# Row maxima of a query tile: one head's two key halves through ScalarE and one fused VectorE read

### Which function is being tuned?

```python
    scores = jnp.einsum('bhqd,bhkd->bhqk', q, k) / np.float32(np.sqrt(d))   # 16 heads, d = 8
    p = jax.nn.softmax(scores, axis=-1)
    o = jnp.einsum('bhqk,bhkd->bhqd', p, v)
    o = o.transpose(0, 2, 1, 3).reshape(b, t, m)
    return o @ wo.T + bo
```

### Which lines change?

In the full attention a query tile of a quad has eight units: two halves of 512 keys for each of four heads. For the fourth head's first half (unit 3 of 8) TensorE no longer writes the scores S0 into a slot for VectorE: it writes S0 - S1 with two matmuls, the second with a negated copy of the queries, into one of the four score slots. ScalarE takes its Relu into a buffer in SBUF (two of them). When the head's second half S1 is there (unit 7), VectorE adds the buffer to it, which is max(S0, S1), and takes the row maximum in the same instruction. GpSimd negates the fourth head's queries once a quad, after the splitting of the maxima of the quad before. The buffers lie in tables that the first projection no longer needs. The causal attention is unchanged.

```diff
--- before.py
+++ after.py
@@ -40,6 +40,7 @@
 VW = D + 1
 NEG = -1.0e30
 SCORE_SLOTS = 4
+SPARES = 2
 WEIGHT_GROUPS = 4
 LATE = 2
 MAX_SLOTS = 3
@@ -799,6 +800,23 @@
     return places
 
 
+def spare_unit(causal, k):
+
+    if causal:
+        return False
+    n = k % (2 * QUAD)
+    return n == QUAD - 1
+
+
+def spare_of(causal, k):
+
+    return k - QUAD if k >= QUAD and spare_unit(causal, k - QUAD) else None
+
+
+def max_step_of(causal, by, k):
+    return ("spare" if spare_unit(causal, k) else "max", by, k)
+
+
 def quad_steps(causal, previous, project, ahead, last=False):
 
 
@@ -844,7 +862,7 @@
         now = []
         while following and following[0][2] < done - 1e-9:
             by, k, _ = following.pop(0)
-            now.append(("max", by, k))
+            now.append(max_step_of(causal, by, k))
 
         steps += now[:len(now) // 2]
         for x in range(PAIRS):
@@ -857,8 +875,8 @@
 def first_steps(causal):
 
     units = max_units(causal)
-    started = {s[1:] for s in quad_steps(causal, False, False, 1) if s[0] == "max"}
-    steps = [("max", by, k) for by in (0, 1) for k in range(len(units))
+    started = {s[1:] for s in quad_steps(causal, False, False, 1) if s[0] in ("max", "spare")}
+    steps = [max_step_of(causal, by, k) for by in (0, 1) for k in range(len(units))
              if (by, k) not in started and unit_starts(units)[k] + by - 1 < LEAD[causal]]
     for h, (by, _) in enumerate(turn_places(causal)):
         if by:
@@ -885,12 +903,20 @@
 class ScoreBanks:
 
 
-    def __init__(self, rounds):
+    def __init__(self, causal, rounds):
         self.scores, self.maxima, self.outputs = {}, {}, {}
-        at = 0
+        self.spares, self.spare_number, self.spare_taken = {}, {}, []
+        at = used = 0
         for quad, plan in enumerate(rounds):
             unit = 0
             for step in plan:
+                used += step[0] in USES
+                if step[0] == "spare":
+                    self.spares[quad + step[1], step[2]] = at
+                    self.spare_number[quad + step[1], step[2]] = len(self.spare_number)
+                    at += 1
+                if step[0] == "max" and spare_of(causal, step[2]) is not None:
+                    self.spare_taken.append(used)
                 if step[0] == "scores":
                     for _ in range(2):
                         self.scores[quad, unit] = at
@@ -904,7 +930,7 @@
 
 
 def attend(nc, outer, name, causal, X, next_norm, V, Q, K, qk_parts, stored, projecting, loaded, w_out, bias_out,
-           ident, ident_bf, halves, mask, mask_row, x_dram, max_dram):
+           ident, ident_bf, halves, mask, mask_row, x_dram, max_dram, spare, minus_q):
 
 
 
@@ -954,6 +980,7 @@
         b_read = sem("b_read")
         masked = sem("masked")
         c_done = sem("c_done")
+        negated = sem("negated")
         out_copied = sem("out_copied")
         neg_ready = sem("neg_ready")
         max_step = sem("max_step")
@@ -987,7 +1014,7 @@
         middle = Round(round_plans, uses(first_plan), PER_ROUND)
         end = Round(last_plans, uses(first_plan), PER_ROUND)
 
-        banks = ScoreBanks([first_plan] + [round_plans[r] for b in range(BATCH - 1) for r in range(1, QUADS + 1)]
+        banks = ScoreBanks(causal, [first_plan] + [round_plans[r] for b in range(BATCH - 1) for r in range(1, QUADS + 1)]
                            + [last_plans[r] for r in range(1, QUADS + 1)])
         turned_ready = [middle.ready(b, QUADS, 0) + 1 + max(
             n for n, step in enumerate(s for s in round_plans[QUADS] if s[0] in USES) if step[0] == "turn_batch")
@@ -1087,6 +1114,18 @@
                     dst = values[:, q % 2]
                 pool.tensor_copy(dst, src).then_inc(values_ready, 1)
 
+            def negate(quad):
+
+                q, s = quad % QUADS, quad % 2
+                pool.wait_ge(loaded[q], 16 * NLOAD * (quad // QUADS + 1))
+                if quad >= 2:
+
+                    pool.wait_ge(b_ready, bank_free(max(at for (n, _), at in banks.spares.items() if n == quad - 2)))
+                apart(pool, passed)
+                x = units[QUAD - 1][1]
+                pool.tensor_scalar(minus_q[:, s], Q[q][:, x * T:(x + 1) * T].rearrange("p (t c) -> p t c", c=P)[
+                    :, :, 0:P], -1.0, None, ALU.mult).then_inc(negated, 1)
+
             def split_maxima(quad, h):
 
                 s = quad % 2
@@ -1149,6 +1188,8 @@
                                     x = X[:, bass.ds(i * CHUNK, CHUNK)].rearrange("p (t c) -> p t c", c=C)
                                     pool.tensor_tensor(x, x, bias_out.unsqueeze(1).broadcast_to([P, CT, C]), ALU.add
                                                        ).then_inc(x_biased, 1)
+                    if step[0] == "max" and step[2] == 0 and not causal:
+                        negate(b * QUADS + r + step[1])
                     if step[0] == "max" and step[2] in half_ends:
                         split_maxima(b * QUADS + r + step[1], half_ends.index(step[2]))
 
@@ -1172,6 +1213,15 @@
 
                     act.wait_ge(a_ready, rnd.ready(b, r, 0))
                 act.copy(out_T[:, h, :], psO[:, :]).then_inc(out_copied, 1)
+
+            def copy_spare(quad, k):
+
+                at, n = banks.spares[quad, k], banks.spare_number[quad, k]
+                act.wait_ge(b_ready, bank_free(at))
+                if n >= SPARES:
+
+                    act.wait_ge(a_free, banks.spare_taken[n - SPARES])
+                act.activation(spare[:, n % SPARES, :], psB[:, at % SCORE_SLOTS, :], ACT.Relu).then_inc(b_read, 1)
 
             def copy_maxima(quad, h):
 
@@ -1197,6 +1247,8 @@
                     copy_out(rnd, b, r, 1, 1)
                     next_root(act, 0, 0)
                 for step in rnd.plans[r]:
+                    if step[0] == "spare":
+                        copy_spare(b * QUADS + r + step[1], step[2])
                     if step[0] == "turn_max":
                         copy_maxima(b * QUADS + r + step[1], step[2])
                     if step[0] == "turn_out":
@@ -1254,7 +1306,15 @@
                         s = (r + step[1]) % 2
                         e, x, pairs, qt, half, n, diagonal = units[step[2]]
                         j = PAIRS * e + x
-                        if diagonal and pairs == 1:
+                        if spare_of(causal, step[2]) is not None:
+                            pair = b * QUADS + r + step[1], spare_of(causal, step[2])
+
+                            dve.wait_ge(b_read, bank_read(banks.spares[pair]))
+                            dve.tensor_tensor_reduce(
+                                bank, bank, spare[:, banks.spare_number[pair] % SPARES, :],
+                                1.0, NEG, ALU.add, ALU.max, maxima[:, s, j * KB + qt, half:half + 1]
+                            ).then_inc(a_free, 1)
+                        elif diagonal and pairs == 1:
 
                             dve.tensor_tensor_reduce(
                                 bank[:, 0:n], bank[:, 0:n], mask_row[:, CHUNK - n:CHUNK],
@@ -1324,6 +1384,20 @@
                                            start=xx == 0 and not (diagonal and pairs > 1), stop=xx == pairs - 1,
                                            skip_group_check=True)
                         mm.then_inc(a_ready, 1)
+                    elif kind == "spare":
+
+                        _, by, k = step
+                        q = (r + by) % QUADS
+                        at = banks.spares[b * QUADS + r + by, k]
+                        pe.wait_ge(b_read, bank_free(at))
+                        e, x, _, qt, _, n, _ = units[k]
+                        s = (b * QUADS + r + by) % 2
+
+                        pe.wait_ge(negated, b * QUADS + r + by + 1)
+                        pe.matmul(psB[:, at % SCORE_SLOTS, :], span(Q[q], 0, e, x, P * qt, P),
+                                  span(K[q], 0, e, x, 0, n), start=True, stop=False)
+                        pe.matmul(psB[:, at % SCORE_SLOTS, :], minus_q[HALF_ROWS * e:HALF_ROWS * (e + 1), s, qt, :],
+                                  span(K[q], 0, e, x, CHUNK, n), start=False, stop=True).then_inc(b_ready, 1)
                     elif kind == "turn_max":
 
                         _, by, h = step
@@ -1567,10 +1641,12 @@
             }, V, qk_b, parts, stored_b, ident[:, :], first_loads(qk_b, loaded_b, False), banks, work)
 
         attend(nc, ctx, "aa", True, X, norms["fa"], V, Q, K, qk_a, stored_a, project_a, loaded_a, wproj[:, :], None,
-               ident[:, :], ident_bf[:, :], halves, mask_bf, mask_row, None, max_dram)
+               ident[:, :], ident_bf[:, :], halves, mask_bf, mask_row, None, max_dram, None, None)
         feed_forward(nc, ctx, "fa", X, norms["fa"], norms["pb"], experts, ident[:, :], None)
         attend(nc, ctx, "ab", False, X, norms["fb"], V, Q, K, qk_b, stored_b, project_b, loaded_b, wb[:, 3, :],
-               bo_sb[:, :], ident[:, :], ident_bf[:, :], halves, mask_bf, mask_row, x_dram, max_dram)
```

(3 more changed lines are left out.)

### Where does the old version spend its time?

How to read it: one execution, slowest core, us unless ns; L and a number is a source line. 1 busy time by engine, 2 the same in 40 slices (tenths; PEclk the granted TensorE clock), 3 DMA queues, 4 the chain that set the end, 5 groups by cost and what they waited for, 6 DMA issues and landing times. The chain is left out here.

```text
span 1609.9 us, 32865 instructions
## 1 busy us (share of the span) xinstructions
PE 1511.8 (94%) x11680; PEld 661.2 (41%) x11680; DVE 1363.3 (85%) x3342; ACT 1162.9 (72%) x2360; POOL 287.7 (18%) x545
## 2 busy tenths in 40 slices
PE   6689999999999899985999999999999999998998
PEld 3324444444444366752233333333333333324666
DVE  6988888888888268887999999999999999963887
ACT  4527777767777667764388887888788878886776
POOL 5812222222222211123012000000000000001110
PEclk9869999999999999988699999999999999999999
DMA  5521111111110000019441111221112121000000
GB/s 155 149 80 32 56 39 40 55 32 56 39 44 22 1 1 1 1 27 145 76 107 31 32 31 32 32 32 32 32 31 32 31 32 22 13 2 1 14 21 21
DMA packets 102291, 65.76 MB, mean 41 GB/s; under 512 B 63448, under 2 KB 87128, under 8 KB 102128
## 3 DMA queue, kind: packets, MB, share of 16 engines
q1 hardware_dynamic: 102128, 63.67, 18.2%
HBM read 46.06 MB, written 17.56 MB: 40 GB/s over the span
## 5 line engine op out<-in xcount | busy, mean ns | idle before, releaser
L1264 DVE TENSOR_REDUCE ab_maxima<-ab_banks 128x1 f32<-128x512 f32 x1024 | 632.7, 683 | 31.6 <-PE ab_banks L1322 28.0
L1218 ACT ACTIVATE ab_weights<-ab_banks 128x512 f32<-128x512 f32 x1024 | 528.4, 602 | 107.5 <-PE ab_banks L1373 107.4
L1218 ACT ACTIVATE aa_weights<-aa_banks 128x512 f32<-128x512 f32 (+1 forms) x640 | 303.4, 560 | 91.7 <-PE aa_banks L1373 91.3
L1373 PE MATMUL ab_banks<-Q,K 64*128 64x512 bf16 x2048 | 271.5, 377 | 0.1
L1264 DVE TENSOR_REDUCE aa_maxima<-aa_banks 128x1 f32<-128x512 f32 (+2 forms) x384 | 226.2, 640 | 52.4 <-PE aa_banks L1322 51.5
L1395 PE MATMUL ab_banks<-ab_weights,ab_values 128*9 128x512 f32 x2048 | 267.8, 595 | 0.4 <-ACT ab_weights L1218 0.4
L1322 PE MATMUL ab_banks<-K,Q 64*128 64x512 bf16 x1024 | 251.8, 396 | 14.8 <-DMA K<-k_parts_b 11.1
L1322 PEld LDWEIGHTS ab_banks<-K,Q 64*128 64x128 bf16 x1024 | 76.5, 93 | 276.9 <-DVE ab_maxima L1264 236.5
L1322 PE MATMUL aa_banks<-K,Q 64*128 64x512 bf16 (+3 forms) x768 | 180.0, 343 | 9.6 <-DVE aa_maxima L1264 2.2
L1373 PE MATMUL aa_banks<-Q,K 64*128 64x512 bf16 (+3 forms) x1536 | 170.6, 325 | 3.1 <-DMA Q<-max_rows_dram 3.0
L1395 PE MATMUL aa_banks<-aa_weights,aa_values 128*9 128x512 f32 (+3 forms) x1536 | 154.3, 489 | 9.4 <-ACT aa_weights L1218 7.5
(11 more groups left out here) (155 smaller groups left out, 1533.4 us busy)
## 6 DMA issues: line engine op xcount, KB each, us to landing
Q<-q_parts_b SPq DMA_DIRECT2D x288, 32.0 KB
K<-k_parts_b SPq DMA_DIRECT2D x288, 32.0 KB
Q<-q_parts_a SPq DMA_DIRECT2D x64, 96.0 KB
K<-k_parts_a SPq DMA_DIRECT2D x64, 96.0 KB
q_parts_a<-qk_split SPq DMA_DIRECT2D x24, 128.0 KB, 2.4
k_parts_a<-qk_split SPq DMA_DIRECT2D x24, 128.0 KB, 2.4
q_parts_b<-qk_split SPq DMA_DIRECT2D x24, 128.0 KB, 2.9
k_parts_b<-qk_split SPq DMA_DIRECT2D x24, 128.0 KB, 3.3
```

Of the source, the lines that this page charges most:

```text
L1218: act.activation(weights[:, weight_slot(b, r, unit), 0:n], psB[:, at % SCORE_SLOTS, 0:n], ACT.Exp, scale=SCALE).then_inc(b_read, 1)
L1264: dve.tensor_reduce(maxima[:, s].rearrange("p (j t) h -> p j t h", t=KB)[:, j:j + pairs, qt, half:half + 1], bank[:, 0:pairs * n].rearrang ...
L1373: mm = pe.matmul(psB[:, slot, at:at + CHUNK - n0], span(K[q], n, e, x, P * kb, P), span(Q[q], n, e, x, CHUNK * h + n0, CHUNK - n0), start= ...
```

### How fast was the old version?

| what | before |
|---|---|
| device time, median of 3 runs | 1612.55 us (1612.2 to 1613.55) |
| the profiled execution | 1611.6 us, span 1609.9 us |
| full attention | about 740 to 1460 us of the span |
| 1060 to 1100 us: PE, DVE, ACT, POOL busy | 40.00, 38.50, 33.45, 2.03 us of 40 |
| 1420 to 1460 us, mostly without maxima: PE, DVE, ACT, POOL busy | 39.99, 14.67, 36.80, 1.91 us of 40 |
| granted TensorE clock in both stretches | 1.00 |

### What did the forecast say?

VectorE was taken to set the pace at 41.3 us a quad. 15 overlapped quads at +1.5 us (slot 0.6, negation 0.9) make +22, first quad -3: about 1631 us; half the loss taken gives 1622 us, 1594 to 1640.

### Faster or slower?

New time over old: 1.0902, so slower.

| | before | changed |
|---|---|---|
| device time, median (range) | 1612.38 us (1612.2 to 1613.55, 4 runs) | 1757.66 us (1757.43 to 1759.76, 4 runs) |
| ratio | | 1.0902, 95% interval 1.0883 to 1.0921 |
| profiled span | 1609.9 us | 1755.8 us |

The change makes the kernel 145.3 us (9.0%) slower, where 1622 us were forecast.

A forecast was written before the change was run, and what follows sets the result against it.

The forecast's parts named there:

- Direction: Whole kernel: faster 0.32, within 0.2% 0.10, slower 0.58.
- The negation's length: GpSimd in the second attention: negating takes 1.2 us after the splitting of the maxima; TensorE stands some 2 us, 0.9 counted.
- The slot: Score slots in PSUM: TensorE's last score waits for the Relu; a pair of groups takes 5.0 us, +0.6 us a quad.
- The half taken off: Overlapped quads: 2.6 us spare on ScalarE and VectorE may absorb part of the two waits, so half of +19 us.
- VectorE sets the pace: Second attention: VectorE reduces scores with hardly a gap, 0.62 us each, 41.3 us for a quad of 64 reductions.
- VectorE's saving: VectorE in each query tile: two reductions become one fused add-and-maximum, saving 0.36 us, 2.9 us a quad.
- The first quad: The first quad's maxima, where ScalarE is idle: give back 3 us.

### Why was the prediction wrong?

The kernel became 145.3 us slower, and runs that undid one cause after the other split that. A difference is here the S0 - S1 that TensorE writes into a score slot for ScalarE's Relu; there are 8 in a quad. Keeping TensorE busy with matmuls whose results are thrown away while it waits for GpSimd's negation gives 29.2 us back (1728.4 us): that is the clock. Negating a quarter of a quad earlier, so that nothing waits, gives 53.3 us more (1675.2 us): that is the wait. Cutting the Relu to 64 of its 512 columns on top of that gives another 45.9 us (1629.2 us): that is the score slot, held until ScalarE has read the difference. 16.9 us are left. They fit TensorE's turn for the second matmul of a difference, about 0.2 us each, but that was not tested on top of the short Relu; left out by itself with the whole Relu in place, this matmul was worth 24.4 us, and there it also delays the Relu. So the main cause is that TensorE, which works in order, waits for two other engines that the change put ahead of it: 82.5 us for GpSimd's negation with the slow clock that follows, and 45.9 us or more of the other 63 us for ScalarE's Relu.

The steps that failed are the two prices and the belief that they would be absorbed. The forecast put 0.9 us a quad for the negation and 0.6 us for the slot, and then took half of the sum off. Measured were 5.5 us (82.5 over 15 quads) and 4.2 us (63 over 15), and nothing was absorbed.

Point by point:

- **Direction: right.** The forecast was slower, with 0.58, at 1622 us and 1594 to 1640; both reasons it gave for the loss were real ones. Both were far too small, and the clock was not among them.
- **The negation's length (mis-sized).** It was estimated at 1.2 us, and no row of the trace before shows that price; the nearest one, GpSimd's copy of 288 columns in 0.42 us, would have made it 1.5 us. It takes 2.77 us for 1024 bf16 columns. TensorE's wait was put at 2 us, of which 0.9 was counted as reaching ScalarE and VectorE. The changed kernel's rows show TensorE idle for 3.36 us, and behind it ScalarE for 4.27 us and VectorE for 5.21 us: with four and three slots ahead of them both run dry, and nothing is covered. The wait alone costs 53.3 us, 3.6 us in each of 15 quads.
- **The clock (not in the sum).** The prediction priced the wait as time lost once. In the wait the granted clock fell from 1.00 to 0.50, that is from 2.4 to 1.2 GHz, and it was still 0.50 four microseconds after the matmuls had resumed. The run with the wait filled kept 1.00 and was 29.2 us faster, 1.9 us a quad. By the Trainium skill, "TensorE: Matmul & The Clock Gate", the section "What's actually happening", half rate is the default and activity is what releases it. In this stretch the trace agrees: the 0.50 came while TensorE stood still, and the 1.00 came back after the matmuls had resumed.
- **The slot (right mechanism, mis-sized nearly tenfold).** That the last score of a group would wait for the Relu's slot was foreseen, at 0.06 us for a pair of groups (5.0 us in place of 4.94). It is 0.55 us (5.49): the group with a difference takes 3.02 us and the other 2.47. The prediction doesn't say how it came to 0.06; its sum of ScalarE's work, 38.7 us a quad, left room for the Relu. But ScalarE's idle time lies where it waits for TensorE, and that is no help where TensorE waits for ScalarE: difference, Relu and the score that needs the slot follow one another. Shortening the Relu from 0.60 to 0.22 us took 45.9 us off, which is 0.38 us for each of 120 differences.
- **The half taken off (wrong).** The sum stood at 1631 us, and half of the loss was struck because ScalarE and VectorE would have 2.6 us a quad to spare. Spare time there can't shorten a wait of TensorE: VectorE's idle time before its reductions rose from 32 to 237 us.
- **"VectorE sets the pace" (half right, and this is why nothing came back).** VectorE was busy 38.50 of 40 us before, its reductions nearly back to back, 0.62 us apart. In the first quad of the kernel before, with no scores between them, they came about 0.60 us apart (30 in 18.02 us), so VectorE was only 3% short of its own pace. But TensorE was busy 40.00 of 40 us, by modelled ends of its matmuls: the two were in step, and relief for VectorE alone could not show. The run with the early negation and the short Relu bears this out. VectorE has 128 instructions less there and waits for TensorE in every group, 108 us before its reductions in place of 32, and a group without a difference still takes TensorE 2.47 us, the same as before. (That the groups of the changed kernel took 2.47 us too would not show it alone, since such a group has four instructions of VectorE as before, one of them fused.) How short TensorE's order could be made was not tried. This run is still 1.1% slower than the kernel before.
- **VectorE's saving (too small, without consequence).** It was priced at 0.36 us for each pair of reductions, from the length of the causal attention's fused instruction with its accumulator read (740 and 141 ns). In the changed kernel's first quad the next reduction starts 0.60 us after the fused one (767.80 and 768.40 us), as behind a plain reduction, so the accumulator read costs nothing and each pair saves a whole reduction.
- **The first quad (wrong sign).** It was to give 3 us back and lost 4: its maxima end at 802.17 us in place of 798.25. There too the first negation is waited for, and VectorE stands 6.2 us.

One question stayed open: moving the difference to the place right behind the scores, with the early negation, gave 1679.7 us against 1675.2. There the difference itself waits 0.59 us for a free slot. So both places that were tried wait; whether a fifth score slot would remove the wait was not tried.

### What carries over to other kernels?

When two engines are both near 100% busy in a loop, relieving one may gain nothing until the other's order has room; look at the length of a whole group on the in-order engine, not at busy shares. Spare time on a third engine does not make work on it free: if the in-order engine needs that work's result, or only the buffer it sits in, within the same group, its duration can be added to the group in full, as all of the 0.38 us cut from the Relu came off the group here. Something needed once per block (here a negated copy) belongs well ahead of its first use, and a wait of some microseconds on TensorE is to be priced with the slow clock after it where the granted clock falls, as it did here.

### What did the hardware show that was not expected?

- GpSimd took 2.77 us for a one-input multiplication of 128 x 1024 bf16 elements in the changed kernel, 2.7 ns for each column; its copy of 128 x 288 float32 took 0.42 us, 1.5 ns for each column.
- After 3.4 us in which TensorE stood still, the slow clock cost 1.9 us more a quad, over half of the wait itself. 14 matmuls that filled the wait kept the clock at 1.00 and got this time back.
- On VectorE the fused add-and-maximum of 512 columns, one operand in PSUM and one in SBUF, advances like the plain reduction of 512 columns: the next instruction starts 0.60 us later, while the 0.14 us read of the accumulator runs beside it.
